# Mixture of experts between two attentions: the tokens in two halves, one after the other, with norm, router and queries placed beside the steps

**Profile.** One profiled execution on the slowest core, in us unless ns is written; L12 is line 12 of the kernel. 1 busy time (PEld: TensorE's weight loads), 2 busy tenths in 40 slices (PEclk: granted clock), 3 DMA queues, 4 the chain that ended last, 5 costly groups with the idle time before them and its releaser, 6 DMA issues. The chain is left out here.

```text
span 1506.0 us, 33442 instructions
## 1 busy us (share of the span) xinstructions
PE 1418.0 (94%) x13683; PEld 589.7 (39%) x13723; DVE 1218.9 (81%) x1655; ACT 1064.1 (71%) x1876; POOL 111.3 (7%) x228
## 2 busy tenths in 40 slices
PE   7999999599889799999999999999999999999976
PEld 3677878444455322222222322322222222222222
DVE  5666556644678899999999999999999999999025
ACT  1411211122255399999999999999999999999962
POOL 0000000300267200000000000000000000000010
PEclk9999999799999899999999999999999999999987
DMA  7822310011110000000000000000000000000000
GB/s 243 284 102 88 119 56 1 22 32 36 45 36 22 14 5 2 2 2 2 2 2 2 2 2 2 2 2 2 2 2 2 2 1 2 2 2 2 2 1 14
DMA packets 31831, 43.53 MB, mean 29 GB/s; under 512 B 4677, under 2 KB 27914, under 8 KB 30794
## 3 DMA queue, kind: packets, MB, share of 16 engines
q1 hardware_dynamic: 31690, 41.53, 8.2%
HBM read 41.00 MB, written 0.52 MB: 28 GB/s over the span
## 5 line engine op out<-in xcount | busy, mean ns | idle before, releaser
L1565 ACT ACTIVATE x_probs<-banks 128x512 f32<-128x512 f32 (+1 forms) x1632 | 876.9, 632 | 30.1 <-PE banks L1466 25.0
L1607 DVE TENSOR_REDUCE x_cmax<-banks 128x2 f32<-128x986 f32 x780 | 859.6, 1176 | 11.8 <-PE banks L1481 10.3
L1499 PE MATMUL banks<-x_probs,v_nat 128*9 128x256 f32 x6464 | 511.6, 384 | 3.0 <-ACT x_probs L1565 0.9
L1466 PE MATMUL banks<-x_qb,kT 64*128 64x512 bf16 (+1 forms) x1632 | 324.2, 379 | 3.7 <-ACT x_probs L1565 3.7
L1481 PE MATMUL banks<-kT,x_qa 64*128 64x493 bf16 x1560 | 300.5, 382 | 6.0 <-DVE x_cmax L1607 5.3
L1481 PEld LDWEIGHTS banks<-kT,x_qa 64*128 64x128 bf16 x1560 | 75.1, 93 | 338.7 <-DVE x_cmax L1607 262.6
L1466 PEld LDWEIGHTS banks<-x_qb,kT 64*128 64x128 bf16 (+1 forms) x1632 | 144.1, 94 | 100.4 <-ACT x_probs L1565 45.3
L1499 PEld LDWEIGHTS banks<-x_probs,v_nat 128*9 128x9 f32 x6464 | 96.9, 88 | 206.3 <-issue 178.5
L496 ACT ACTIVATE a_pr<-a_ms,a_nmax 128x6404 f32<-128x6404 f32 x8 | 45.1, 5644 | 148.4 <-DVE a_nmax L393 148.4
L420 DVE COPY a_pT<-banks 128x512 f32<-128x512 f32 (+1 forms) x104 | 69.0, 670 | 57.7 <-PE banks L305 57.7
L326 PE MATMUL banks<-a_pT,a_ctx 128*128 128x128 f32 (+1 forms) x816 | 109.7, 278 | 4.7 <-DVE a_pT L420 4.7
(11 more groups left out here) (245 smaller groups left out, 910.2 us busy)
## 6 DMA issues: line engine op xcount, KB each, us to landing
a_ms<-in_fside_1xSxS_dram SPq DMA_DIRECT2D x6, 3202.0 KB, 10.4
a_ms<-in_fside_1xSxS_dram SPq DMA_DIRECT2D x10, 512.0 KB, 4.4
a_chunk<-in_ctx_dram SPq DMA_DIRECT2D x12, 256.0 KB, 3.9
p_chunk<-in_ctx_dram SPq DMA_DIRECT2D x12, 256.0 KB, 2.9
a_ms<-in_fside_1xSxS_dram SPq DMA_DIRECT2D x1, 1154.0 KB, 8.0
m_w<-in_L_ffn_w_gate_dram SPq DMA_DIRECT2D x16, 64.0 KB, 1.8
m_w<-in_L_ffn_w_up_dram SPq DMA_DIRECT2D x16, 64.0 KB, 1.9
m_w<-in_L_ffn_w_down_dram SPq DMA_DIRECT2D x16, 64.0 KB, 1.9
```

Source lines behind the costliest of these rows:

```text
L1466: pe.matmul(bank[0:rows, :], kT[half, pair_of(u), kt * P:kt * P + rows], qb[half, u % 2, :], start=True, stop=True).then_inc(ring_ready, 1)
L1499: mm = pe.matmul(ps[ACC][at:at + HD + 1, first:first + n], vn[0:rows, kt, 2 * pair_of(u) + h, :], probs[0:rows, (u * KT + kt) % PB, h, fir ...
L1565: nc.scalar.activation(probs[0:rows, tile % PB, h, :], bank_of(item)[0:rows, :], ACT.Exp).then_inc(ring_done, 1)
L1607: nc.vector.tensor_reduce(cmax[:, u % 2, job // PIECES, job % PIECES, :], big[:, M_BANK + 2 * (n % 2):M_BANK + 2 * (n % 2) + 2, 0:PN], AX_ ...
```

**Old kernel.**

| | us |
|---|---|
| median of 3 runs | 1507.59 (1506.46 to 1508.42) |
| profiled execution, its own time | 1507.72 |
| its span in the trace | 1506.0 |
| TensorE (PE) busy | 1418.0 (94%) |
| VectorE (DVE) busy | 1218.9 (81%) |
| ScalarE (ACT) busy | 1064.1 (71%) |
| GpSimd (POOL) busy | 111.3 (7%) |

**Task.**

```python
x = x + xattn0(layernorm(x), ctx, ctx, mask)      # one head, 6404 keys, float mask
x = x + ffn0(layernorm(x))                        # 16 routed experts and a shared one
x = x + xattn1(layernorm(x), ctx, ctx)            # 16 heads of width 8, 6404 keys
x = x + ffn1(layernorm(x))                        # 9 paths, one by argmax

def ffn0(x):
    scores = sigmoid(x @ gate_w.T)                          # (1024, 16)
    _, inds = top_k(scores + expert_bias, 8)
    selected = take_along_axis(scores, inds)
    selected = selected / selected.sum(-1) * 2.826
    combine = one_hot(inds) . selected                      # (1024, 16), zero where not chosen
    h = silu(einsum('sd,eid->sei', x, w_gate)) * einsum('sd,eid->sei', x, w_up)
    y = einsum('sed,se->sd', einsum('sei,edi->sed', h, w_down), combine)
    return y + (silu(x @ shared_gate.T) * (x @ shared_up.T)) @ shared_down.T

def xattn1(q, k, v):                                        # k = v = ctx
    qh, kh, vh = q @ Wq.T + bq, k @ Wk.T + bk, v @ Wv.T + bv     # split into 16 heads
    return softmax(qh kh.T / sqrt(8)) vh @ Wo.T + bo
```

**Change tried.** Three helpers, `HalfNorm`, `Route` and `Queries`, hold the norm, the router and the query projection of one half (4 tiles, 512 tokens) in small pieces. `experts` takes the place of `moe_ffn_0`: 34 steps, of which the first 17 take the first half of the tokens through all experts, and the other 17 the second half; the turned weights of all experts are kept in a part of `kT` that isn't used yet. At given steps (`beside`) each engine does a piece of something else: norm and router of the second half during the first 17 steps; norm, queries and the first transposed queries of the first half, and the turning of the query, key and value weights, during the other 17. Norm and router of the first half run in the last three query tiles of the first attention, with the turning of expert 0's weights; the router's weights and bias and expert 0's weights are loaded there. `project_keys` norms and projects only the second half, and no longer makes the first queries. Hardware loops in the attention's last part and in the experts are written out. The column of `pick` that spreads a weight is broadcast as an operand, where before a 128-column copy was stored. The probabilities' buffer of the second attention is allocated earlier and shared. The ones column of the values is set at the end of the keys' block.

Cut to its core:

```diff
+class HalfNorm:                       # (Route and Queries are cut in the same way)
+    def take_stats(self, link):       # bn_stats of 4 tiles
+    def take_variance(self, link):    # bn_aggr of 4 tiles, + EPS
+    def take_root(self, act):         # ScalarE: Sqrt of 128x4
+    def invert(self, dve, link):      # reciprocal
+    def apply(self, tiles):           # (x - mean) * rstd, a tile at a time
+    def turn(self, pe, bank, ident):  # 4 transposes
+    def keep_turned(self, dve, bank): # one copy 128x512
...
 def cross_attention_0(nc, g, a):
+            def beside(t, gi):                              # TensorE
+                if t == ST - 2 and gi == 4:
+                    pe.wait_ge(scores_masked, ST * (NCH + 1))
+                    norm.turn(pe, ps[0], ident)
+                    pe.wait_ge(early.small_in, early.SMALL)
+                    pe.transpose(ps[1][:, 0:E_ALL - 1], router, ident[0:E_ALL - 1, 0:E_ALL - 1]
+                                 ).then_inc(early.router_turned, 1)
+                    pe.wait_ge(early.w_in, early.W_IN)
+                    for j in range(3):
+                        mm = pe.transpose(ps[2][:, j * D:(j + 1) * D], early.w_nat[:, j, :], ident[:, :])
+                    mm.then_inc(early.w_turned, 1)
+                if t == ST - 2 and gi == 7:
+                    pe.wait_ge(early.router_kept, 1)
+                    route.logits(pe, ps[1], early.routerT[:, :])
+                if t == ST - 1 and gi == 3:
+                    turn_output(t - 1, 0)
+                if t == ST - 1 and gi == 9:
+                    pe.wait_ge(early.w_kept, 1)
+                    route.turn(pe, ps[2], g["identb"])
...
+            def beside(t, gi):                              # VectorE
+                if t == ST - 3 and gi == 4:
+                    dve.wait_ge(x_done, HT)
+                    norm.take_stats(link)
...
+                if t == ST - 3 and gi == 11:
+                    norm.apply(range(2, HT))
+                if t == ST - 2 and gi == 5:
+                    norm.keep_turned(dve, ps[0])
...
+                if t == ST - 2 and gi == 11:
+                    route.select(dve, link, early.bias[:, :])
...
+                if t == ST - 1 and gi == 11:
+                    route.keep_turned(dve, ps[2])
...
-def moe_ffn_0(nc, g, a):
...
+def experts(nc, g, a):
...
+            def beside(n):                                  # TensorE
+                if n == 3:
+                    norm.turn(pe, ps[1], ident)
+                if n == 5:
+                    route.logits(pe, ps[1], early.routerT[:, :])
+                if n == 14:
+                    route.turn(pe, ps[1], identb)
+                if n == 17:
+                    pe.wait_ge(ahead.small_in, ahead.SMALL)
+                    for j in range(3):
+                        mm = pe.transpose(ps[7][:, j * D:(j + 1) * D], ahead.w_nat[:, j, :], ident[:, :])
+                    mm.then_inc(wq_turned, 1)
+                if n == 19:
+                    pe.wait_ge(wq_kept, 1)
+                    turn_result(0, ps[7])
+                if n == 25:
+                    q_norm.turn(pe, ps[0], ident)
+                if n == 27:
+                    queries.project(pe, ps[7], wTq[:, 0, :])
+                if n == 32:
+                    pe.wait_ge(q_split, 1)
+                    turn_first_queries(pe, qn, identb, ps[0], qa_turned)
+
+            for n in range(STEPS):
+                gate_up(n)
+                spread(n)
+                if n < E:
+                    turn_weights(n + 1)
+                if n > 0:
+                    down(n - 1)
+                beside(n)
+            down(STEPS - 1)
+            turn_result(1, ps[7])
...
+            norm.take_root(act)                             # ScalarE
+            for n in range(STEPS):
+                gate(n)
+                if n < E:
+                    keep_weights(n + 1)
+                beside(n)      # n 6: Sigmoid; 18: query weights; 22: Sqrt; 33: first queries
...
+            norm.take_stats(link)                           # VectorE
+            norm.take_variance(link)
+            for n in range(STEPS):
+                combine(n)
+                beside(n)      # n 0: norm; 3: turned norm; 7 to 14: router; 17: result of half 0;
+                               # 20, 21, 23, 25: norm of the queries; 28 to 30: queries and their parts
+            keep_result(1)
+            add_result(1, ps[7])
...
 def project_keys(nc, g, a):
...
             turn_chunk(0)
             turn_chunk(1)
-            pe.wait_ge(w_kept, 1)
             for j in range(GT):
                 project(0, j)
-            pe.wait_ge(xn_ready, ST)
...
             turn_chunk(2)
...
             for j in range(GT):
                 project(1, j)
+            norm.turn(pe, ps[7], ident)
+            queries.project(pe, ps[6], wT[:, 0, :])
             step(-1)
-            pe.wait_ge(q_split, 1)
-            turn_first_queries(pe, qn, identb, ps[SBK], qa_turned)
-            pe.wait_ge(qa_kept, 2)
+            pe.wait_ge(queries.kept, queries.no + 1)
             for s in range(CHUNKS):
                 step(s)
```

More of the change, by code:

```diff
@@ new lines, with __init__, load, make_pick @@
+class Early:
+    W_IN, SMALL = 48, 32
+    def __init__(self, nc, ctx, g):
+        self.bias = ctx.enter_context(nc.sbuf_tensor("e_bias", [P, E_ALL - 1], F32))
+        self.routerT = ctx.enter_context(nc.sbuf_tensor("e_routerT", [P, E_ALL - 1], F32))
+        self.pick = ctx.enter_context(nc.sbuf_tensor("e_pick", [P, E_ALL], BF16))
+        self.xnT = g["on"][:, :, :, :].rearrange("p t h d -> p (t h d)")
+        self.w_nat = g["prefetched"].w_nat
+        self.wT = g["last"].w2
+        self.splitT = g["last"].w1[:, 0:BANK // 2].bitcast(BF16)
+        self.w_in = ctx.enter_context(nc.semaphore("e_w_in"))
+        self.small_in = ctx.enter_context(nc.semaphore("e_small_in"))
+        self.pick_made = ctx.enter_context(nc.semaphore("e_pick_made"))
+        self.w_turned = ctx.enter_context(nc.semaphore("e_w_turned"))
+        self.w_kept = ctx.enter_context(nc.semaphore("e_w_kept"))
+        self.router_turned = ctx.enter_context(nc.semaphore("e_router_turned"))
+        self.router_kept = ctx.enter_context(nc.semaphore("e_router_kept"))
+    def load(self, sp, a, router):
+        sp.dma_start(router, a["L0_ffn_gate_w"]).then_inc(self.small_in, 16)
+        sp.dma_start(self.bias[:, :], a["L0_ffn_expert_bias"].partition_broadcast(P)).then_inc(self.small_in, 16)
+        for j, name in enumerate(("L0_ffn_w_gate", "L0_ffn_w_up", "L0_ffn_w_down")):
+            sp.dma_start(self.w_nat[:, j, :], a[name][0, :, :]).then_inc(self.w_in, 16)
+    def make_pick(self, nc, link):
+        link(nc.gpsimd.memset(self.pick[:, :], 0.0))
+        for part in range(ROUTE_PARTS):
+            made = nc.gpsimd.affine_select(out=self.pick[:, :], in_=self.pick[:, :], compare_op=ALU.not_equal, fill=1.0,
+                                           base=-part * E_ALL, pattern=[[-1, E_ALL]], channel_multiplier=1)
+            if part < ROUTE_PARTS - 1:
+                link(made)
+        made.then_inc(self.pick_made, 1)
@@ L119, in cross_attention_0 @@
         q_tile_ready = sem("a0_q_tile_ready")
+        early = g["early"]
+        router = w_nat[0:E_ALL - 1, 0, :]
+        room = chunk[:, :, :, :].rearrange("p s n d -> p (s n d)")
+        norm = HalfNorm(nc, g["norm_signals"], 0, half_of(x, 0), half_of(xn, 0), columns_of(early.xnT, 0),
+                        room[:, 0:HalfNorm.ROOM])
+        route = Route(nc, g["route_signals"], 0, norm, early.splitT,
+                      room[:, HalfNorm.ROOM:HalfNorm.ROOM + Route.ROOM])
         x_in, w_in, ctx_in = sem("a0_x_in"), sem("a0_w_in"), sem("a0_ctx_in")
@@ L201, in _ @@
             sp.dma_start(ctx_nat[0:KR, KF, :], ctx_rows[KF * P:NK, :]).then_inc(ctx_in, 16)
+            sp.wait_ge(wT_kept, 1)
+            early.load(sp, a, router)
             with sp.Fori(1, ST // 2) as i:
@@ L329, in weigh @@
                         mm.then_inc(pv_done, 1)
+                    beside(t, gi)
             scores(1, 1)
@@ L336, in _ @@
             scores(3, 1, output=1)
[L337 to L343, removed]
+            for t in range(2, ST - 2):
+                weigh(t, t % 2)
+                scores(t + 2, t % 2, output=t)
+            weigh(ST - 2, 0)
+            weigh(ST - 1, 1)
+            turn_output(ST - 1, 1)
         @block.vector
@@ L403, in next_queries @@
                 dve.tensor_copy(q_tile[:, slot, :], qT[:, bass.ds(t * P, P)]).then_inc(q_tile_ready, 1)
+            def beside(t, gi):
+                if t == ST - 3 and gi == 4:
+                    dve.wait_ge(x_done, HT)
+                    norm.take_stats(link)
+                if t == ST - 3 and gi == 5:
+                    norm.take_variance(link)
+                if t == ST - 3 and gi == 10:
+                    norm.invert(dve, link)
+                    norm.apply(range(0, 2))
+                if t == ST - 3 and gi == 11:
```

(113 more changed lines are left out.)

668 lines of the change are left out of this document (319 added, 349 removed).

**Outcome.** Change in run time: -1.0%.

| | before | after |
|---|---|---|
| median, us | 1507.84 (4 runs, 1506.46 to 1508.42) | 1492.92 (4 runs, 1489.63 to 1494.93) |
| profiled execution, its own time | 1507.72 | 1491.04 |
| its span | 1506.0 | 1489.3 |
| TensorE busy | 1418.0 | 1423.2 |
| VectorE busy | 1218.9 | 1214.6 |

The ratio is 0.9899, with a 95% interval of 0.9884 to 0.9915: 14.9 us less. The busy times hardly move, so what went is waiting. Busy time by stretch shows where: first the kernel before, cut at the last attention tiles, the experts, the head of the keys (up to the first reduction of a score piece), and the second attention with the last layer (columns as in the earlier trace rows).

A forecast was written before the change was run, and what follows sets the result against it. TensorE sets the pace where fed, with a serial head between attention and expert loop. Gains of 24 - 15 = 9 us there and 5 us at the keys give 1507.6 - 9 - 5 = 1493.6 us, between 1485 and 1502.

The forecast's parts named there:

- The head of 24 us: Between first attention and the experts' loop: about 24 us of the 30.3 us serial stretch are norm, router and waiting.
- The costs: Taken off the 24 us: 3 us in the attention tail, 5 in the steps, 2 between stages, 5 of stalls.
- the change of stages: Between attention and the experts' steps: leaving one stage and filling the next costs 2 us.
- The keys' head: Before the second attention's keys: queries already there and the key chain starting behind half a norm gain another 5 us.
- The way to the other side: Inside attention and steps: inserted VectorE pieces slowed, each step waiting some 0.5 us more, 17 us in all, ending at 1511 us.

**Why the prediction was right, and where its terms were wrong.**

**The outcome and its cause.** The prediction was 1493.6 us, and 1492.92 us was measured. The cause it named is the one that the runs show: before, norm and router of all 1024 tokens were a chain of waits between the attention and the experts' steps, and now they run beside work that keeps TensorE fed. With both halves' norm and router made serial again, and all else as changed, the kernel took 1505.95 us, which cannot be told from the time of before (ratio 0.9995, 0.9982 to 1.0008), and its experts lasted 126.56 us, where they lasted 126.29 before and 111.20 in the changed kernel. So the placement is worth about 13 us. Without it halves, kept weights, written-out loops, GpSimd's shorter work and the queries placed early together gain nothing in the experts; by the interval they gain at most 2.7 us in the time, and in a trace 5.0 us up to the first scores of the second attention, which the last layer then partly took back. The first half's part, put back alone, cost 5.4 us; the second half's 8.3 us.

**The head of 24 us: right in size.** I had taken some 24 us between the attention's end and the experts' steps for norm, router and waiting. By the trace, from the attention's last addition to the first step's product of gate and up, steps already done taken back, it was 24.8 us, and 4.35 us are left. Part of it was something else: GpSimd ran constants beside the norm, and with that work shortened and moved, and nothing else changed, the norm of 8 tiles fell from 6.81 to 2.14 us and the kernel took 1503.54 us, 4.3 us less than before (interval 0.9 to 5.0). This isn't a share of the 14.9 us: the kernel with both halves serial has that shorter work too.

And TensorE's clock was down in the head of the kernel before. This is the busy time by stretch: the length, the busy times of TensorE, its weight loads, VectorE, ScalarE and GpSimd, the granted clock, and the DMA's share and rate.

```profile
278.40:284.80 6.40, 0.02 (x1) 0.02 (x1) 6.32 (x7) 1.77 (x2) 6.26 (x5) 0.50 0.11 32
284.80:287.60 2.80, 1.95 (x8) 1.55 (x9) 1.38 (x2) 0.00 (x0) 2.29 (x2) 0.50 0.00 0
287.60:291.00 3.40, 3.38 (x16) 3.40 (x17) 0.00 (x0) 0.00 (x0) 0.00 (x0) 0.50 0.00 0
291.00:297.10 6.10, 6.10 (x13) 2.73 (x14) 4.86 (x35) 2.16 (x3) 0.00 (x0) 0.63 0.01 1
```

TensorE worked 0.02 us of the first 6.40; in that stretch and the next two the granted clock was 0.50, so 1.2 of its 2.4 GHz, and the transposes of the norm and the products of the router ran at that rate. While the first expert's products kept it busy (6.10 of 6.10 us) the clock rose, 0.63 in the mean, and in the steps behind it was 1.00. In the changed kernel it is 1.00 throughout the experts. What the low clock cost the head is an estimate: 8 transposes of that shape take 1.06 us at 1.00 (the keys' chunks, with the added products) and took 1.97 here, and by the changed kernel's 0.96 us for 8 router products the 16 here would take 1.9 us instead of 3.56, so about 2.5 us. The Trainium skill, "TensorE: Matmul & The Clock Gate", section "What's actually happening", says the same in general: the gate's default is the lower rate, and activity releases it. The trace agrees on both levels: 0.50 behind the idle stretch, 1.00 in the steps.

**The costs: too high.** I took 15 us off the 24: 3 in the attention's tail, 5 of TensorE's work and 5 of stalls in the steps, 2 for the change of stages. The tail grew by 1.8 us; the steps took 3.11 us instead of 2.95, 5.4 us in all for work and stalls together; the change of stages, which I had at 2, left 4.35 us. That is 11.5 us, so this term was too high by 3.5 us, most of it stalls: TensorE idled 1.95 us in the changed kernel's steps, in waits for weights and for ScalarE and in none for VectorE. The change of stages alone cost more than I gave it. I had added stalls on top of work, while each step of 2.95 us left VectorE 1.6 us free and most pieces were cut to less than that.

**Left out: the loops.** I gave no price to the loops that were written out. With the loops written out alone the attention's last addition came 1.6 us earlier; the time, 1505.87 us, has an interval that reaches no change (0.9982 to 1.0002).

**The keys' head: 5 us forecast, 2.5 us measured.** I had the chain of the keys, from the experts' last addition to the first reduction of a score piece, start behind half a norm, and the first queries gone from it. Both happened, yet in the changed kernel's trace TensorE came in at a granted clock of 0.68 (0.72 in the 2.9 us behind that). In two kernels with the same keys' block whose clock was 1.00 there, one with a few products added and one with both halves serial, the stretch was 17.35 and 16.93 us and not 18.60: 3.7 and 4.1 us less than before. With one half put back, at a clock of 0.76 and 0.83, it was 18.19 and 18.37 us. So the lower clock went with 0.8 to 1.7 us of the missing 2.5. Besides that the second half's norm now runs beside GpSimd's split of the first keys (3.18 us for 4 tiles, where 4 tiles took 1.12 us in the steps), and its query projection stands ahead of the first key transposes. That this order holds the rest was not tried.

**The way to the other side** was VectorE slowed in the inserted pieces, 0.5 us a step. It did not come: each norm tile took 0.34 us in the steps, where the 8 tiles before took 6.81 us. GpSimd was busy 3.65 us in the whole of the experts, not 13.88, and its constants, made to wait for the norm, began at 279.59 us, when the norm's last tile had ended.

So the total was right to 1 us, and in part by luck: the terms were off in opposite directions, the head less its costs by 4 us and the loops by 1.4 us one way, the keys' head by 2.5 us the other, with 0.5 us lost behind the keys' head. By the traces that makes 16.7 us and not 14; the medians gained 14.9, since the profiled execution (1491.04 us) was faster than the median of its kernel.

**What to carry to other kernels.**

A serial head between two stages that keep TensorE fed can be won back for most of its length, less the work that moves: here about 13 us of 24.8. Cutting the tokens in two pays only if both halves' heads find a place beside other work: made serial again, the two half heads lasted 12.1 and 9.6 us, 21.7 together, where the whole one lasted 24.8, and 20.7 with GpSimd kept away from its norm. Look first at what else runs in a head: shortening GpSimd's constants and moving them away from the norm gave 4.3 us on the kernel before, without moving anything else. Price inserted pieces against the idle time of each step, and don't add stalls where the pieces fit into it.

**What the runs showed of the hardware that I had not expected.**

After the same short waits TensorE's clock fell in some traces and stayed in another. At the end of the experts, with gaps of 0.48, 0.79 and 1.05 us between its last products, the granted clock of the next 2.8 us was 0.68 in the changed kernel, 0.76 and 0.83 in the kernels with one half put back, and 1.00 in the kernel with both halves serial. In the kernel before, with gaps of 0.48, 0.35 and 1.33 us, it was 1.00; with nothing but its loops written out, and gaps of the same size, 0.85. What tips it is not shown. Nor does a lower clock always cost the stretch: with the loops written out alone the keys' head took 21.21 us, in the kernel before 21.07.

The last layer, whose code is the same in all these kernels, took from 42.6 to 47.4 us in the eight traces. In the changed kernel's trace a 14 us stretch of it reads

```profile
1461.20:1475.20 14.00, 10.09 (x46) 4.83 (x45) 8.65 (x47) 5.08 (x8) 0.00 (x0) 0.94 0.00 1
```

and in the trace with the added products the same part reads

```profile
1459.10:1473.10 14.00, 12.99 (x43) 5.24 (x42) 5.78 (x35) 5.07 (x7) 0.00 (x0) 0.73 0.00 1
```

with 0.94 and 0.73 as granted clocks, and 43.0 and 47.4 us from its first addition to the end. That is as large as most of the effects above. Whether it is also what sets runs of one kernel apart, as 1489.63 and 1494.93 us, is not shown, since one execution of each kernel was traced. The stretches of a trace, up to the last common event, tell kernels apart where the times don't.
